# Attention steps of a fused block: the third score product ahead of the first transposed probabilities, part of a grouping on VectorE, values transposed first, four statistics moved

**Profiler page.** One profiled execution on the slowest core, in us unless ns is written; L12 is line 12 of the kernel. 1 busy time (PEld: TensorE's weight loads), 2 busy tenths in 40 slices (PEclk: granted clock), 3 DMA queues, 4 the chain that ended last, 5 costly groups with the idle time before them and its releaser, 6 DMA issues.

```text
span 481.4 us, 7693 instructions
## 1 busy us (share of the span) xinstructions
PE 464.3 (96%) x2394; PEld 294.6 (61%) x2394; DVE 321.2 (67%) x678; ACT 345.7 (72%) x652; POOL 69.1 (14%) x136
## 2 busy tenths in 40 slices
PE   6999999999999999999899899999999999999993
PEld 3666655665665655654899666646655665555652
DVE  6456657778687857678798975567657755664344
ACT  3798777788688878796466546686768676776674
POOL 4332811500041001121121120001000010000000
PEclk9999999999999999999999999999999999999997
DMA  8992240222032300000000002002210211020002
GB/s 281 357 328 90 89 147 24 87 67 62 3 85 65 82 0 1 1 1 1 1 0 2 1 1 65 23 0 89 54 36 0 87 44 44 0 87 1 1 1 93
DMA packets 29381, 28.89 MB, mean 60 GB/s; under 512 B 3232, under 2 KB 19872, under 8 KB 29344
## 3 DMA queue, kind: packets, MB, share of 16 engines
q1 hardware_dynamic: 29344, 28.45, 19.3%
HBM read 21.10 MB, written 4.19 MB: 53 GB/s over the span
## 4 chain that ended last, share of the span: by engine, by line
PE 87%; DVE 4%; ACT 4%; issue 1%; DMA 1%; SPq 0%; ACTq 0%; DVEq 0%
PE bank L499 64%; PE bank L516 12%; PE bank L590 3%; PE bank L638 2%; PE bank L404 2%; PE bank L428 2%; PE bank L615 1%; DMA stage<-in_L_ffn_w_up_dram 1%; PE bank L628 1%; ACT inter L752 1%; DVE doubled L1016 1%; ACT signs L754 1%; ACT t_xhi L703 1%; PE bank L449 1%; DVE stage L1278 0%
## 5 line engine op out<-in xcount | busy, mean ns | idle before, releaser
L1016 DVE SCALAR_TENSOR_TENSOR doubled<-signs,inter 128x512 int16<-128x512 int8 (+1 forms) x116 | 80.5, 694 | 63.9 <-ACT signs L727 43.4
L1025 DVE SCALAR_TENSOR_TENSOR inter<-bank,up_scale,inter 128x512 f32<-128x512 f32 (+1 forms) x86 | 64.2, 746 | 69.5 <-PE bank L499 63.7
L499 PE MATMUL bank<-t_xhi,t_wgate 128*128 128x512 f32 (+1 forms) x348 | 103.4, 418 | 0.7 <-ACT t_xhi L703 0.7
L720 ACT ACTIVATE inter<-bank,silu_scale 128x512 f32<-128x512 f32 (+1 forms) x88 | 60.5, 687 | 54.2 <-PE bank L499 51.3
L499 PE MATMUL bank<-t_xhi,t_wup 128*128 128x512 f32 (+1 forms) x348 | 98.1, 403 | 0.0
L499 PE MATMUL bank<-t_xlo,t_hgate 128*128 128x512 f16 (+1 forms) x348 | 89.7, 380 | 0.0
L499 PE MATMUL bank<-t_xlo,t_hup 128*128 128x512 f16 (+1 forms) x348 | 89.4, 379 | 0.0
L733 ACT ACTIVATE ints<-doubled 128x512 int8<-128x512 int16 (+1 forms) x116 | 72.8, 627 | 10.7 <-DVE doubled L1016 10.6
L499 PEld LDWEIGHTS bank<-t_xhi,t_wgate 128*128 128x128 f32 (+1 forms) x348 | 63.9, 186 | 18.2 <-ACT t_xhi L703 0.9
L499 PEld LDWEIGHTS bank<-t_xhi,t_wup 128*128 128x128 f32 (+1 forms) x348 | 64.5, 186 | 16.7
L727 ACT ACTIVATE signs<-inter 128x512 int8<-128x512 f32 (+1 forms) x86 | 53.3, 620 | 24.1 <-DVE inter L1025 23.9
(11 more groups left out here) (105 smaller groups left out, 481.2 us busy)
## 6 DMA issues: line engine op xcount, KB each, us to landing
stage<-in_L_ffn_w_gate_dram SPq DMA_DIRECT2D x20, 256.0 KB, 5.8
stage<-in_L_ffn_w_up_dram SPq DMA_DIRECT2D x20, 256.0 KB, 4.3
stage<-in_L_ffn_w_down_dram SPq DMA_DIRECT2D x20, 256.0 KB, 4.6
out_dram<-x_res SPq DMA_DIRECT2D x15, 256.0 KB, 2.0
x_res<-in_L_attn_x_dram SPq DMA_DIRECT2D x3, 1024.0 KB, 9.6
stage<-xn SPq DMA_DIRECT2D x48, 64.0 KB, 2.0
x_res<-in_L_attn_x_dram SPq DMA_DIRECT2D x4, 256.0 KB, 3.6
stage<-in_L_ffn_w_gate_dram SPq DMA_DIRECT2D x2, 192.0 KB, 5.8
```

The lines of the kernel that those rows point to most:

```text
L499: last = nc.tensor.matmul(to[0:isz[i], 0, :], w[:, k, P * i:P * i + isz[i]], m.xt[part][:, k, :], start=(opens and k == 0), stop=(closes a ...
L720: nc.scalar.activation(inter[0:n, i % 2, :], bank[GATE_BANK + i % 2][0:n, 0, :], ACT.Silu, scale=silu_scale[0:n, i:i + 1] if m.ternary els ...
L1016: nc.vector.scalar_tensor_tensor(doubled[0:n, p, :], signs[0:n, p, :], -0.5, inter[0:n, p, :], ALU.mult, ALU.add).then_inc(s.doubled, 1)
L1025: nc.vector.scalar_tensor_tensor(inter[0:n, i % 2, :], bank[UP_BANK + i % 2][0:n, 0, :], up_scale[0:n, i:i + 1] if m.ternary else 2.0, int ...
```

**Starting point.**

| what | us |
|---|---|
| median of 3 runs | 484.46 |
| the profiled execution, its own time | 483.32 |
| its span in the trace | 481.4 |
| TensorE matmuls busy | 464.3 (96%) |
| VectorE busy | 321.2 (67%) |
| ScalarE busy | 345.7 (72%) |
| GpSimd busy | 69.1 (14%) |

**Task.**

```python
x = x + 0.5 * ffn(layernorm(x), w_gate, w_up, w_down)
h = layernorm(x)
q = jnp.transpose(h, (2, 0, 1))                       # 512 positions, 8 x 256 each
scores = jnp.einsum('lnc,lmc->lnm', q, q) / 256 ** 0.5
prob = jax.nn.softmax(scores, axis=-1)
msg = jnp.einsum('lnm,lmc->lnc', prob, q)
x = x + (h + jnp.transpose(msg, (1, 2, 0)))
x = x + 0.5 * ffn(layernorm(x), w_gate, w_up, w_down)
```

**Modification.** TensorE: in step 0 the scores of step 2 come before the transposed probabilities 0, and wait in addition for two tiles grouped by VectorE; values 0 are transposed between scores 0 and scores 1; in every looped step the values of k + 1 are transposed before the probabilities of k. ScalarE: values 0 are copied before the exponentials 0. VectorE: it groups the last batch of step 2 itself, takes the maximum of scores 1 after the division of probabilities 0, and masks scores 2 before the division of probabilities 1; `step_stats(4)` moves from behind the last division into step 5, ahead of masking scores 7. GpSimd: the grouping of step 2 covers 7 of 8 batches and starts once two tiles fewer of h are done.

```diff
--- before.py
+++ after.py
@@ -641,14 +641,17 @@
 
             def attend(k, b):
 
+                if isinstance(k, int) and k == 0:
+                    pe.wait_ge(s.grouped_late, ST * 2 + ST // CC)
+                    scores(k + 2, b)
+                    turn_probs(k, b)
+                    turn_values(k + 1, 1 - b)
+                    messages(k, b)
+                    return
+                turn_values(k + 1, 1 - b)
                 turn_probs(k, b)
-                turn_values(k + 1, 1 - b)
-                if isinstance(k, int) and k == 0:
-                    messages(k, b)
-                    scores(k + 2, b)
-                else:
-                    scores(k + 2, b)
-                    messages(k, b)
+                scores(k + 2, b)
+                messages(k, b)
 
             if m.ternary:
                 pe.wait_ge(ident_made, 3)
@@ -662,8 +665,8 @@
             blocks(pe, 0, ffn_block)
             keep_clock(24)
             first_scores(0, 0)
+            turn_values(0, 0)
             first_scores(1, 1)
-            turn_values(0, 0)
             steps_of_attention(pe, attend)
             turn_values(NK - 1, 1)
             turn_probs(NK - 2, 0)
@@ -902,8 +905,8 @@
                 for st in range(ST):
                     keep_x(0, st)
             blocks(act, 0, ffn_block)
+            keep_values(0, 0)
             exps(0, 0)
-            keep_values(0, 0)
             steps_of_attention(act, attend)
             exps(NK - 1, 1)
             keep_probs(NK - 2, 0)
@@ -1249,7 +1252,7 @@
                 n, c = tile // CC, tile % CC
                 dve.wait_ge(s.h_rstd, len(PARTS) * (NB - 1) + st + 1)
                 nc.vector.tensor_scalar(
-                    group[k][:, c, :, LG * n:LG * (n + 1)],
+                    group[k % 2][:, c, :, LG * n:LG * (n + 1)],
                     x_res[:, tile, LS * k:LS * (k + 1)].rearrange("p (g l) -> p g l", g=GR), h_mv[:, st, 0:1],
                     h_rs[:, st:st + 1], ALU.subtract, ALU.mult).then_inc(s.grouped_late, 1)
 
@@ -1258,16 +1261,24 @@
                 nc.vector.tensor_scalar(h_res[:, last_tile(st), :], x_res[:, last_tile(st), :], h_mv[:, st, 0:1],
                                         h_rs[:, st:st + 1], ALU.subtract, ALU.mult).then_inc(s.h_done, 1)
 
-            def mask_scores(k, b):
+            def add_mask(k, b):
 
                 dve.wait_ge(s.scores_ready, k + 1)
                 at_least(dve, s.exp_done, k - 1)
                 nc.vector.scalar_tensor_tensor(masked[b][:, :, :], quarters(SCORE_BANK + b), SCORE_SCALE,
                                                mask[:, :, :].broadcast_to([P, GR, P]),
                                                ALU.mult, ALU.add).then_inc(s.masked, 1)
+
+            def max_of_scores(k, b):
+
                 dve.wait_ge(s.masked, k + 1)
                 nc.vector.tensor_reduce(neg_max[:, b, :], masked[b][:, :, :], AX.X, ALU.max,
                                         negate=True).then_inc(s.neg_max, 1)
+
+            def mask_scores(k, b):
+
+                add_mask(k, b)
+                max_of_scores(k, b)
 
             def softmax(k, b):
 
@@ -1306,12 +1317,17 @@
 
             def attend(k, b):
                 if isinstance(k, int) and k == NK - 3:
+                    step_stats(k - 1)
                     mask_scores(k + 2, b)
                     softmax(k + 1, 1 - b)
                     add_messages(k, slice(0, B))
                     return
-                if not (isinstance(k, int) and k == 0):
-                    step_stats(k - 1)
+                if isinstance(k, int) and k == 0:
+                    mask_scores(k + 2, b)
+                    softmax(k + 1, 1 - b)
+                    add_messages(k, slice(0, B))
+                    return
+                step_stats(k - 1)
                 softmax(k + 1, 1 - b)
                 mask_scores(k + 2, b)
                 add_messages(k, slice(0, B))
@@ -1358,16 +1374,19 @@
             blocks(dve, 0, ffn_block)
             dve.wait_ge(mask_made, 2 * B)
             mask_scores(0, 0)
-            mask_scores(1, 1)
+            dve.wait_ge(s.turned_value, CC)
+            for st in range(ST - ST // CC, ST):
+                group_tile(2, st)
+            h_apply_last(2)
+            add_mask(1, 1)
             softmax(0, 0)
-            for st in range(2, ST):
-                h_apply_last(st)
+            max_of_scores(1, 1)
+            h_apply_last(3)
             if m.ternary:
 
                 nc.vector.tensor_reduce(worst[:, 0:1], viol[:, :], AX.X, ALU.max).then_inc(s.worst_row, 1)
             steps_of_attention(dve, attend)
             softmax(NK - 1, 1)
-            step_stats(NK - 4)
             step_stats(NK - 3)
             add_messages(NK - 2, slice(0, B))
             step_stats(NK - 2)
@@ -1410,12 +1429,12 @@
 
                 nc.gpsimd.memset(stage[:, CHECK0 + IT - 1, :], 0.0).then_inc(cleared, 1)
 
-            def group_step(k, b):
+            def group_step(k, b, batches=slice(0, B)):
 
                 at_least(pool, s.scores_ready, k - 1)
                 at_least(pool, s.turned_value, CC * (k - 1))
                 for c in range(CC):
-                    group_positions(nc.gpsimd, k, b, c, slice(0, B)).then_inc(s.grouped, 1)
+                    group_positions(nc.gpsimd, k, b, c, batches).then_inc(s.grouped, 1)
 
             rstd_ln(0)
             if m.ternary:
@@ -1454,8 +1473,11 @@
                                         ALU.pow).then_inc(s.h_rstd, 1)
             if not m.ternary:
                 group_first_steps()
+            pool.wait_ge(s.h_done, NT - ST // CC)
+            group_step(2, 0, slice(0, B - 1))
             pool.wait_ge(s.h_done, NT)
-            with pool.Fori(1, NK // 2) as k2:
+            group_step(3, 1)
+            with pool.Fori(2, NK // 2) as k2:
                 group_step(2 * k2, 0)
                 group_step(2 * k2 + 1, 1)
             if m.ternary:
```

**Estimate beforehand.** TensorE was taken to bound the attention. Moving scores 2 into its hole saves 1.79 us, less 0.5 us of delay, with nothing for loop order or statistics: 1.3 us less, 483.2 us, range 482.3 to 484.5.

**After the run.** The kernel now needs 0.69% less time.

The kernel with the change takes 481.13 us (median of 5 runs, 480.67 to 481.45) against 484.46 us before (5 runs, 483.97 to 485.23): a ratio of 0.9931, 95% interval 0.9917 to 0.9944, or 3.33 us less.

A forecast was written before the change was run, and what follows sets the result against it.

The forecast's parts named there:

- a delay priced at 0.5 us: First attention step: division of probabilities 0 ends at 235.5 instead of 235.2 us, plus 0.2 us on copy and restart.
- the moved statistics: Looped attention steps: the statistics fit into VectorE's 1.51 us of idle time before scores 7 are masked; given 0.
- TensorE's hole: Step 0, before probabilities 0 are transposed: TensorE idles 1.99 us; scores 2, ready in time, fill it, taking 1.79 us off.
- In the loop, transposing values first ... adds nothing to a packed engine: Looped attention steps: values first gives the division 0.87 us more slack, keeps the lead, but gains nothing on packed TensorE.
- a late division of step 1: Attention step 1: part of the slower case, the late division stalls TensorE as well; end about 486 us, slower 0.09.
- The feared pile-up on VectorE: Attention loop: VectorE falls behind after the longer first step, statistics delay masking scores 7; about 486 us, slower 0.09.

**Why the prediction was wrong in size and right in direction.**

The forecast was 1.3 us less, all of it from the first attention step; the time fell by 3.33 us. Two things were wrong: inside the attention, the loop order was put at nothing and the wait that the first step opens was not in the sum; outside it, the forecast had no term at all. In size the attention missed by 0.54 us (1.84 against 1.3): 0.28 us is a delay priced at 0.5 us that cost 0.22, 0.21 us a wait in a later step, and 0.05 us the moved statistics. Scores, values and probabilities with a number are those of the attention step of that number.

**The main cause of the measured gain.** The attention, from the start of its first score product to the first transposed row after it, went from 46.15 to 44.31 us, 1.84 us less. Two parts make it, and each needs the other. With the new first step alone (scores 2 ahead of probabilities 0, with all that makes them ready) the stretch was 45.30 us, 0.85 less. Transposing values before probabilities in the looped steps took another 0.93 us off that (44.37 us), though in the kernel before that same order was worth 0.23 us (45.92 us) and nothing measurable in the time. The four moved statistics gave the last 0.05 us.

**TensorE's hole: right.** Before the change TensorE waited 1.99 us for probabilities 0, and the forecast put the 1.79 us of scores 2 there, ready in time. The trace after has the wait at 0.26 us, and both groupings done at 232.6 us, ahead of the 232.9 us at which scores 2 begin.

**"In the loop, transposing values first ... adds nothing to a packed engine": this step failed.** In the kernel before, TensorE was packed up to the transposes of probabilities 1, but only because scores 2 stood in front of the division of step 1 and hid it. Taken out of there, they opened a new wait: with the first step alone, TensorE stood idle for 0.89 us before probabilities 1. From probabilities 0 to probabilities 1 it was 4.34 us by way of ScalarE's copy, ScalarE's exponentials and VectorE's division, and TensorE had 3.46 us of work. Three extra products of 0.81 us put into that gap left the stretch at 45.30 us, which shows it to be idle time. With values first, the transposes of values 2 run in the gap. That saves the 0.89 us and the 0.21 us by which the transposes behind the wait were longer, and costs 0.17 us because the values take 1.04 us there instead of 0.87: 0.93 us, as measured. So the loop order is what turned 0.85 us into 1.78. The forecast did say that this order gives the division 0.87 us more slack, and it named a late division of step 1 as its danger, but neither stood in its sum. The sum came near the true gain of the attention (1.3 against 1.84 us) because the two left-out terms, the new wait and the loop order that fills it, nearly cancel. That is luck, not a step of the working.

**"The end of the division at 235.5 instead of 235.2 us, and 0.2 us more on the copy and the restart": over-sized.** Of the 0.5 us given back, the division cost 0.05 us (the transposes of probabilities 0 begin 6.72 against 6.67 us after the start of the attention). The mask of scores 1 ended at 233.83 us, and in the kernel before the maximum of scores 1 ended at 233.84 us, so the division met nearly the same moment. The maximum's move bought that: put back in front of the division, it delayed probabilities 0 by 0.73 us and the whole stretch with them (45.04 us). A further 0.17 us went where the forecast had none: the eight transposes of values 2 took 1.04 us instead of 0.87. ScalarE was copying values 1 out of the same PSUM banks, one copy up to 238.45 and one up to 238.93 us, and the program makes each half of the transposes wait for one of them; the halves started at 238.50 and 238.99 us. Without that pause little would have been gained: the division of step 1 ended at 239.35 us, only 0.12 us before its transposes began, where steps 2 to 5 have 0.73 us. The sum up to scores 3 is -1.79 + 0.05 + 0.17 = -1.57 us, and the trace has -1.58.

**The rest of the loop and the statistics: a small term missed.** Behind the start of scores 3 the stretch is 0.26 us shorter. 0.21 us of it is the wait for the division of step 2, which the kernel before had at 245.37 us (its transposes took 0.65 us there, and 0.44 in an unbroken train). Either part removes it, the first step as well as the loop order: behind scores 3 it was 32.71 us with the one alone and 32.70 us with the other, against 32.92 us before. The other 0.05 us is the statistics, which the forecast had at 0. In the trace of the whole change VectorE ends them at 261.43 us, the moment at which it begins to mask scores 7, so they fit with nothing to spare. The feared pile-up on VectorE did not come.

**No term outside the attention: 1.5 of the 3.33 us, and these put the time below the range.** The medians differ by 3.33 us, the attention by 1.84. With the attention's part alone the time would be 484.46 - 1.84 = 482.62 us, inside the forecast's range of 482.3 to 484.5. The two traces have 0.15 us of the rest ahead of the attention and about 0.4 us behind the last addition to x, where no instruction was changed. The start of the attention moved by itself: 228.24 to 229.54 us in eight traces, and the latest of them is a kernel that has nearly the whole change. The end took 3.6 to 4.4 us in the four traces that hold both the new first step and the loop order, and 4.5 to 4.9 us in the other four; that may be the change's doing or chance, since there are one or two traces of each kernel. The shortest end came after a last addition at 476.71 us, later than in two of the longer ones, so an earlier end of the work does not explain it. The feed-forward layer between stayed at 202.11 to 202.19 us. Measured again on one chip, the medians differed by 2.09 us (483.59 to 481.5, ratio 0.9946, interval 0.9931 to 0.9962).

A part of the rest goes with the clock that TensorE was granted. Its mean is on record for 44 executions of the kernel before, and they fall into two groups: 24 at 0.994 to 0.999 of full speed took 482.34 to 483.97 us, and 20 at 0.989 to 0.993 took 483.72 to 486.14 us. The 49 executions of the kernels in which scores 2 come first were all at 0.994 or above; of those with the loop order alone, which keeps the wait of 1.99 us, 5 of 10 were at 0.992 or 0.993. At 0.994 or above, the second measurement has medians of 483.28 us before and 481.5 us after, 1.78 us apart, which is close to the attention's 1.84. For the first measurement the kernel before has no clocks on record, but three of its five runs are longer by 0.4 us or more than all 24 of the upper group. Whether the wait of 1.99 us brings the lower clock was not tried, and no kept trace is from the lower group: in all eight the granted clock is 1.00 until TensorE's last product has ended, and falls to half of that, from the level of 2.4 GHz to that of 1.2 GHz, in the last microseconds. So 1.84 us are shown; the other 0.2 to 1.5 us stay open, with the clock as the likely part and the length of the end, which was not tried, as another.

The Trainium skill (PSUM — Partial Sum Buffer, section "Engine vs sequencer instructions") says that TensorE's products start and complete in program order. The traces agree: with the first step alone, the transposes of values 2 and the products of scores 3 did not pass the transposes of probabilities 1 during the 0.89 us of waiting; only rewriting the order let them.

**What to carry to other kernels.**

An instruction that is moved into a hole leaves a place, and what it hid there becomes visible: follow the chain of the other engines from the hole to the next point at which they meet, here 4.34 us against 3.46 us of work left. Look for the piece of independent work that fits the new gap before judging the first move; measured one at a time, these two gave 0.85 and 0.23 us, together 1.78. When a forecast adds up one stretch of a kernel, ask also how much the whole time moves without it: here 0.2 to 1.5 us of the difference in the medians did not come from that stretch. And on an engine that others wait for, run what the next waiter needs first: the maximum of the next step in front of this step's division cost its full 0.73 us.

**What the runs showed of the hardware.**

In the chain of waits the four float32 transposes of the probabilities took 0.65 to 0.66 us where TensorE had waited for a division (235.14 us with the whole change, 245.37 us in the kernel before), and 0.44 us in an unbroken train, both at a granted clock of 1.00: a wait costs about 0.22 us beyond its idle time. The traces show where it goes: in a train one transpose starts 0.11 us after the other and about 0.16 us before the other's end, and that overlap is lost; after a wait the second one starts 0.16 us behind the first, not 0.11. The ends of products in a trace are modelled, so the sum is firmer than its two parts. The Trainium skill (TensorE: Matmul & The Clock Gate, section "Single matmul latency") gives a lone bf16 product at the full clock a fixed part of 398 cycles, which is 166 ns, on top of its columns; the measured 0.22 us for a float32 group is somewhat larger, and no run shows whether it is the same thing.

Two traces of one program repeat a stretch of 44 us in which the transfer engines move 1 GB/s to 0.01 us (44.31 and 44.32), while its whole time ran over 1.7 us in ten executions (480.96 to 482.67).

Executions of one program can differ in the mean clock granted to TensorE, and their time goes with it: for the kernel before, the median was 483.28 us at 0.995 to 0.999 (19 runs) and 484.97 us at 0.989 to 0.993 (12 runs) on the same chip. Between typical means of the two groups, 0.996 and 0.992, lies a full-speed clock of about 1.9 us in 483 (an estimate), of the size of the 1.69 us between the medians. Where in the kernel the lower clock was granted no trace shows.
